# Attention: where plane maxima, scales and low parts stand among the first units' rows

### What is the reference?

```python
ckv = x @ w_kv + b_kv
key = concatenate([ckv @ w_ku + b_ku, x @ w_kr + b_kr], axis=-1)
q_lat = x @ w_q + b_q
query = concatenate([q_lat @ w_qu + b_qu, q_lat @ w_qr + b_qr], axis=-1)
value = ckv @ w_vu + b_vu
q, k, v = heads(query), heads(key), heads(value)      # 16 heads of 32
scores = where(causal, q @ k.T, -inf)
at = softmax(scores / sqrt(32))
out = (at @ v) @ w_o + b_o
```

### What was edited?

Four maxima of planes 2 and 3 (items 16 to 19) move back, one by one between row maxima of unit (0, 1). The scales of a plane are no longer made right behind its second maximum, but as an entry of their own in the order. The last four low parts, which stood one behind each of four rows ahead of the first column, now stand with two rows between each, in the stretch where the columns of (0, 0) run.

```diff
--- before.py
+++ after.py
@@ -56,21 +56,22 @@
     def take(n):
         return [next(r) for _ in range(n)]
 
-    order = [("hi", 1), ("item", 14)] + take(4) + [("peak", 14), ("item", 15), ("lo", 2)] + take(2) + [("lo", 3)] + take(2)
-    order += [("item", 16), ("peak", 15)] + take(2) + [("item", 17), ("item", 18)] + take(2) + [("peak", 16), ("peak", 17)]
-    order += [("item", 19)] + take(2) + [("hi", 2)] + take(2)
+    order = [("hi", 1), ("item", 14)] + take(4) + [("peak", 14), ("item", 15), ("lo", 2)] + take(4) + [("lo", 3)]
+    order += [("item", 16), ("item", 17)] + take(2) + [("peak", 15), ("item", 18)] + take(2) + [("item", 19)] + take(4)
     return order
 
 
 def behind_opening(rows, turn):
 
     r = iter(rows)
-    order = [("peak", 18), ("peak", 19), ("item", 20), ("item", 21), ("hi", 3)]
+    order = [("item", 20), ("item", 21)]
     for n in range(3):
-        order += [next(r), ("item", 22 + n)]
-    order += [turn, ("item", 25)]
-    for n in range(4):
-        order += [next(r), ("lo", 4 + n)] + ([("item", 26 + n)] if n < 2 else [])
+        order += [next(r)] + [("item", 22 + n)] * (n < 2)
+    order += [turn, ("item", 24), next(r), ("peak", 16), ("item", 25), next(r), ("peak", 17), ("item", 26), next(r)]
+    order += [("item", 27), ("scale", 2), next(r), ("hi", 2), next(r), next(r), next(r), next(r)]
+    order += [next(r), ("peak", 18), next(r), ("peak", 19), next(r), ("lo", 4), ("scale", 3), next(r), ("hi", 3)]
+    for n in range(5, 8):
+        order += [next(r), ("lo", n), next(r)]
     return order + list(r)
 
 
@@ -1497,6 +1498,8 @@
                 for n in range(IN_CORE):
                     if plane(ITEMS[n]):
                         peak(b, n)
+                    if n in COMPLETE:
+                        scale(b, COMPLETE.index(n))
                     if ITEMS[n] == ("in", 2, 0):
                         for m in range(2):
                             split_lo(b, m)
@@ -1509,7 +1512,6 @@
                 if n in COMPLETE:
                     after(0)
                     dve.tensor_reduce(asc[:, g, 0:2], mxq[:, g, :, :], AX.X, ALU.max).then_inc(sm["p_max"], 1)
-                    scale(b, g)
 
             def scale(b, g):
 
@@ -1542,6 +1544,8 @@
                         split_lo(b, g)
                     elif kind == "peak":
                         peak(b, g)
+                    elif kind == "scale":
+                        scale(b, g)
                     if kind == "row":
                         h, t, c = e[2:]
                         w = min(512, (t + 1) * P - 512 * c)
```

### What does the profiler show before the change?

The page is one execution under the profiler, slowest core; times in us unless marked ns, Lnnn a source line. Parts: engine busy times, 40 slices in busy tenths (PEclk is TensorE's granted clock), DMA queues, the critical chain, the costliest instruction groups (busy, mean ns, idle before and its releaser), DMA issues. The chain is left out here.

```text
span 1201.3 us, 17848 instructions
## 1 busy us (share of the span) xinstructions
PE 1059.9 (88%) x5862; PEld 476.8 (40%) x5862; DVE 890.0 (74%) x2207; ACT 803.6 (67%) x1193; POOL 376.2 (31%) x406
## 2 busy tenths in 40 slices
PE   0677899998889789999999699999999799998886
PEld 0233455554444333232244233232344345554443
DVE  4867899999985787885243787884225889999893
ACT  5368988898743546566713556667646988999762
POOL 1311254544554041100220041102211134544456
PEclk9898899998999989999999989999999899999999
DMA  9445333233000225200001143210043433344000
GB/s 367 126 89 102 71 71 58 54 67 67 27 1 1 53 63 115 54 37 2 1 4 36 36 101 77 54 37 2 1 83 76 88 71 71 72 88 89 19 19 35
DMA packets 28105, 74.62 MB, mean 62 GB/s; under 512 B 5332, under 2 KB 7767, under 8 KB 23255
## 3 DMA queue, kind: packets, MB, share of 16 engines
q0 software_dynamic: 7456, 39.33, 17.5%
q1 hardware_dynamic: 20536, 33.99, 8.9%
HBM read 56.37 MB, written 4.21 MB: 50 GB/s over the span
## 5 line engine op out<-in xcount | busy, mean ns | idle before, releaser
L859 ACT ACTIVATE arena<-arena,X 128x2048 int8<-128x2048 f32 x154 | 307.9, 2005 | 18.3 <-issue 10.4
L919 ACT ACTIVATE arena<-zP,asc 128x512 f32<-128x512 f32 (+3 forms) x384 | 200.7, 582 | 110.9 <-PE zP L706 80.0
L549 PE MATMUL zP<-T,arena 128*128 128x512 f16 x1024 | 248.1, 393 | 0.0
L597 PE MATMUL oP<-T,arena 128*128 128x512 f16 x832 | 199.9, 384 | 0.9 <-DVE arena L1438 0.9
L549 PEld LDWEIGHTS zP<-T,arena 128*128 128x128 f16 x1024 | 103.3, 101 | 125.6 <-issue 16.9
L815 ACT ACTIVATE arena<-zP,sc 128x512 f32<-128x512 f32 x128 | 87.0, 686 | 69.9 <-PE zP L549 69.7
L597 PEld LDWEIGHTS oP<-T,arena 128*128 128x128 f16 x832 | 81.7, 99 | 80.2 <-issue 6.3
L702 PE MATMUL zP<-arena 98*128 98x512 f16 (+3 forms) x384 | 110.8, 334 | 0.9 <-ACT arena L919 0.7
L1124 POOL TENSOR_TENSOR arena<-arena 128x512 f32<-128x512 f32 x16 | 20.3, 1271 | 257.7 <-DVE arena L1582 235.9
L1552 DVE CUSTOM_DVE_ANT_0 scored<-hP,causal 128x128 bf16<-128x128 f32 (+3 forms) x170 | 80.9, 485 | 21.5 <-PE hP L681 20.2
L681 PE MATMUL hP<-arena 96*128 96x512 f16 (+3 forms) x256 | 83.6, 345 | 14.3 <-DVE mx L1552 11.0
(11 more groups left out here) (206 smaller groups left out, 1797.6 us busy)
## 6 DMA issues: line engine op xcount, KB each, us to landing
arena<-bz_row POOLq DMA_DIRECT2D x32, 1024.0 KB, 8.0
arena<-arena SPq DMA_DIRECT2D x168, 64.0 KB, 2.0
arena<-in_w_synT SPq DMA_DIRECT2D x4, 1024.0 KB, 8.1
arena<-in_w_outT SPq DMA_DIRECT2D x4, 1024.0 KB, 14.9
x_sb<-in_b_o POOLq DMA_DIRECT2D x2, 2048.0 KB, 17.9
out_dram<-x_sb SPq DMA_DIRECT2D x16, 256.0 KB, 2.0
x_sb<-in_x SPq DMA_DIRECT2D x3, 1024.0 KB, 13.9
arena<-in_w_o SPq DMA_DIRECT2D x2, 1024.0 KB, 5.2
```

Of the source, the lines that this page charges most:

```text
L549: mm = pe.matmul(zP[:, c * CW:(c + 1) * CW], part[:, g % 2, k, :], T1[:, k, c * CW:(c + 1) * CW], start=(n == 0 and k == 0), stop=(n == 1 ...
L597: mm = pe.matmul(o, part[:, k, :], T2[:, k, :], start=(c == 0 and n == 0 and k == 0), stop=False)
L859: act.activation(junk[:, counted[0] % 2, :], Z[:, g % ZR, :], ACT.Sign, bias=X[:, 2, k:k + 1], accum_out=S[:, k:k + 1]).then_inc(sm["cnt"], 1)
L919: act.activation(PT[:, m // 4 % 2, h, q0:512], colP[m % 3][:, q0:512], ACT.Exp, scale=asc[:, g, 10:11]).then_inc(sm["exp_done"], 1)
```

### What were the times without the change?

| what | value |
|---|---|
| median of 3 runs | 1203.69 us (1200.65 to 1203.73) |
| the profiled execution, its own time | 1203.05 us |
| its span | 1201.3 us |
| PE (TensorE) busy | 1059.9 us, 88% |
| DVE (VectorE) busy | 890.0 us, 74% |
| ACT (ScalarE) busy | 803.6 us, 67% |
| POOL (GpSimd) busy | 376.2 us, 31% |
| mean granted TensorE clock | 0.969 |
| rows on PE, L681 | 384 instructions, 397.7 us to 816.2 us |

### What did the forecast say?

VectorE was taken to bound each batch's opening. Per batch, 3.5 us lost less 1.1 gained gave 2.4, taken as 1.7 after absorption, twice: 1203.7 + 3.4 = 1207.1 us, range 1199 to 1213 us.

### Did it help?

Slower: a run takes 0.64% more time than it did.

The changed kernel takes 1209.78 us (median of 5 runs, 1207.62 to 1211.48), the kernel before 1201.74 us (5 runs) in the same comparison. The ratio is 1.0064, with a 95% interval of 1.0053 to 1.0076: about 8 us slower. The profiled execution of the changed kernel took 1210.77 us, with a span of 1209.0 us, 7.7 us over the span of before.

A forecast was written before the change was run, and what follows sets the result against it.

The forecast's parts named there:

- VectorE bounds the opening; the first column comes 8 us earlier: Opening of each batch: TensorE mostly waits for row banks VectorE must reduce; work moved out brings the first column 8 us earlier.
- Its later count of two maxima behind the column: Between first column and last maximum of plane 0: two maxima, 1.2 us, within 7.4 us of VectorE work now there.
- VectorE has no room behind that column, so the last maximum of plane 0 comes only 1 us earlier: Behind the first column: 7.4 us of added VectorE work and some 3 us idling before it leave about 1 us gained.
- The count of VectorE's own work: Behind the first column: two maxima 1.2, four low parts 4.8, scales 1.4, together 7.4 us of VectorE work.
- The load of the stack of plane 1 needs 9.8 us, the rows behind the last low part 6.3 us, so TensorE waits about 3.5 us: Before the first row of plane 1: the load starts after the last low part, so in-order TensorE waits about 3.5 us.
- The sum, 2.4 us lost per batch, of which 0.7 is absorbed by gaps behind: Per batch: 3.5 us lost less 1.1 gained is 2.4; some absorbed by gaps behind, so 1.7 us taken, twice.
- the absorption: Gaps behind the wait in each batch: they take up some of the 2.4 us lost, leaving 1.7 us.
- The way to the other side: Stack load overlaps columns, lands in time; each batch keeps 2.5 to 3 us, 1198 us; faster by over 0.3%: chance 0.27.

### Why was the prediction right in direction and less than half the size?

**Main cause.** The change moves the last four low parts of the queries and keys behind the first score column. Two things cost time, they overlap, and together they are nearly all of the 8 us. First, the copy that fills the stack of plane 1 may start only when the last low part is done, because the stack takes over the memory from which the parts are made; that is now 5.3 us later in the first batch (the part starts at 433.19 instead of 427.15 us, in a batch that begins 0.73 us later) and 7.9 us later in the second, and TensorE, which works in order, waits for the copy. Second, VectorE is crowded in the column stretch, TensorE waits on it row by row, its granted clock is at the lower of two levels for longer (0.57 over 420 to 440 us, against 0.74), and then the first products with V take 1.94 instead of 1.06 us and leave VectorE idle for 1.6 us. With the copy's wait taken away alone, the kernel took 1208.6 us (1204.4 to 1210.3); with TensorE kept busy by useless matmuls alone, 1211.4 us; with both, 1203.5 us, 0.11% (0.02 to 0.19%) over the kernel before. The same four low parts, moved alone in the kernel before, cost 1.03%, with the wait and with the slow products. The second cost does not hang on the low parts alone: with them back ahead of the first columns and the opening as changed, the wait was gone, but the products still took 1.94 us and the kernel 1206.8 us.

**VectorE bounds the opening; the first column comes 8 us earlier.** Right: 421.42 instead of 429.10 us, in a batch that starts 0.73 us later, so 8.4 us. One reading was off: the prediction has four maxima of planes 2 and 3 leave the stretch ahead of that column, but only two did; the other two ran at 416.10 and 417.63. Its later count of two maxima behind the column is the right one.

**VectorE has no room behind that column, so the last maximum of plane 0 comes only 1 us earlier.** Here the prediction failed in size. It was 0.35 us later in the first batch and 3.65 us later in the second. The count of VectorE's own work was sound: with TensorE kept busy by useless matmuls that maximum came 1.1 us earlier in the first batch, as summed, and 0.2 us earlier in the second. What the sum left out is that TensorE stands idle while VectorE works off what was moved (2.38 us before the row at 428.44), that its clock was at the lower level from 421.4 to 438.3 us, and that the slow products then held VectorE up for 1.60 us.
The Trainium skill (TensorE: Matmul & The Clock Gate, Part 1) says of this clock that "the default state is throttled, and activity releases the throttle", with 1.2 and 2.4 GHz as the two levels. The traces agree: eight products took 1.94 us at the one level and 1.06 us at the other, and with the waits filled with matmuls the granted clock from 420 to 440 us was 0.91 instead of 0.57.
In the second batch more came on top. The last maximum of unit (0, 0) came 2.6 us earlier there, as in the first batch, but the clock then fell twice: the first two value items behind it took 3.00 and 1.44 us, where at the full clock of the first batch they took 1.88 and 1.02, and the lower clock lasted on into the last maxima (0.79 over 700 to 720 us).

**The load of the stack of plane 1 needs 9.8 us, the rows behind the last low part 6.3 us, so TensorE waits about 3.5 us.** The mechanism is right, and the load took 10.0 us. In the changed kernel the wait is 2.24 and 1.82 us, because the gap in the late maxima gives the copy 1.6 us more; with TensorE kept busy it is 3.87 and 3.85 us.

**The sum, 2.4 us lost per batch, of which 0.7 is absorbed by gaps behind.** In the first batch the sum was near, in part by luck, since the wait was smaller than forecast and the gain was missing: the first row of plane 1 came 2.7 us later. But nothing was absorbed, and 3.06 us were lost. Behind the wait more matmuls ran at the lower clock: the second set of eight products behind it took 1.51 us instead of 0.85. In the second batch the first row of plane 1 came 5.6 us later, for the most part by the last maximum of plane 0, which was 3.65 us late and not 1 us early; 0.9 us of that was made up behind it, and 4.65 us were lost. So the term that missed most is the time of that last maximum; the absorption, which no row had shown, is the smaller one. The forecast of 3.4 us in all stands against 8.0 measured; the range of 1199 to 1213 us held it.

**The way to the other side** was that the copy still lands in time. It did not in either batch. Without that wait the change did not win either: with memory of its own for that stack it took 1208.6 us, and with TensorE kept busy as well it was still 0.11% over the kernel before.

What stays open: the useless matmuls were not tried in the kernel before, where the clock is also down to 0.74 for 20 us; so how much of the 1203.5 us is owed to filling that helps either order is not known. It can hardly be the gap behind the slow products, since those already took 1.06 us there and VectorE had no gap behind them. How much the wait costs by itself is not settled either, as the four runs without it spread over 6 us. And why the opening as changed keeps the clock down even with the low parts back (0.58 from 420 to 440 us, gaps of 3.12 and 2.33 us ahead of two rows) was not parted further.

### What carries over to other kernels?

Before moving the last producer of a buffer, look up what else waits for it: here a small operation on VectorE also released the memory for a copy that takes 10 us, and the rows behind it had 3 us to spare. When work goes from a stretch where TensorE is idle anyway into one where it is to run densely, count its short waits there too, since they can lower its clock and then hold up the very engine that caused them. And where two limits end at nearly the same point, take away both: here one alone gave back 1.2 us by the median (with runs that spread over 6 us), the other alone nothing, the two together 6.3 us.

### What did the hardware show that was not expected?

- The clock fell although TensorE had been nearly always busy: in the changed kernel it was 17.64 us busy of the 20 us from 400 to 420, with 1.38 and 1.69 us as its longest gaps, and just behind the second of these matmuls went to twice their time (0.63 us for 98x512 instead of 0.38). In the kernel before, a gap of 2.66 us before 411.85 had no fall behind it; the fall came at about 420.8 us (two value matmuls took 2.02 us instead of 1.02), just behind a further gap of 1.59 us before 419.72.
- Executions of the same program can differ by 6 us: with its own stack memory the changed kernel took 1204.4 us at a mean clock of 0.971, and 1208.1 to 1210.3 us at 0.964 to 0.966. With the gaps filled, the same kernel's twelve runs had 0.972 to 0.980. That the clock makes the difference is not shown: in the kernel before, 1201.5 us went with 0.967 and 1203.6 us with 0.972.
- Useless work on TensorE paid where it stood in waits and nothing else held the next rows up: 54 extra matmuls took 5 us off the kernel whose stack had memory of its own. The kernel whose copy was late took 1.6 us more with them, by medians whose intervals overlap.
